# A vision tower on one core: the transposed values leave PSUM through ScalarE, under a new order of all steps

## The chip, the core and the metric

The kernel runs on one core of a Trainium2 chip. The metric is the device time of one execution in microseconds; several executions are timed and their median is compared. The core has five engines that work side by side, each through its own queue in order: TensorE (PE in the profile, its weight loads PEld), VectorE (DVE), ScalarE (ACT), GpSimd (POOL) and SyncE (SP, which only issues transfers here). They wait for each other through semaphores.

## What is computed

The input is 64 images of 3 x 96 x 96. The reference, cut to what matters:

```
h = tokens(x)                  # 36 patches of 16x16x3, layernorm, linear to 256, layernorm, + position; a class token: 37 tokens
h = h + attn0(layernorm(h))    # 16 heads of 16, rotary position on q and k, causal softmax
h = h + ffn(layernorm(h))      # 256 -> 1024 -> 256, inputs quantised to 8 bits, weights to -1/0/1,
                               # between them a convolution over 3 neighbouring tokens and silu
h = h + attn1(layernorm(h))    # 16 heads of 16, a learned relative bias on the scores, softmax
h = h + moe(layernorm(h))      # 16 experts 256 -> 512 -> 256 with gelu, the 2 best per token, weighted; + its own input
```

All of it is float32 at the boundaries; the quantised products run in bfloat16, which holds their integers exactly.

## The kernel before

The program has three parts. `setup_embed` builds the tokens and stores them in device memory. `tower` runs the two attention layers and the feed-forward layer between them. `experts` gathers tokens by expert, 52 tiles of 128, and runs the expert layers. In between, `routing` picks two experts for each token: VectorE computes the destinations, and POOL writes 48 small scatters to device memory (line 365).

The tower takes 8 images at a time (296 tokens). There are two contexts, a and b, each with its own buffers and its own four of the eight PSUM banks, and each goes through four iterations. An iteration has five stages: project0, attend0, ffn, project1, attend1. In a project stage the normalised tokens are transposed and multiplied to queries, keys and values; in layer 0 TensorE also rotates queries and keys, and VectorE multiplies by the sine and adds (lines 980 and 987). `spread_keys` (line 993) lays the keys out by head with a mask.

An attend stage goes over four pairs of images. For a pair, TensorE computes the scores (`scores`, line 1464) into banks 0 and 1; VectorE takes each row's maximum and subtracts it (`max_and_shift`, lines 1010 and 1012); ScalarE takes the exponential (`exponent`, line 1314); TensorE transposes the probabilities (`transpose_prob`, line 1477) into banks 2 and 3; ScalarE copies them to SBUF (`evacuate_prob`, line 1320); TensorE multiplies them with the values (`weigh_values`, line 1489); VectorE divides (`divide`, lines 1019 and 1023); TensorE transposes the result (`transpose_y`, line 1498), ScalarE copies it (line 1328), and TensorE applies the output projection (line 1506).

Ahead of the pairs the values of the whole stage are brought into the layout that `weigh_values` needs. ScalarE lays them out by head (`value_rows`, line 1308), and TensorE transposes them in four steps (`value_transposes`, line 1442), each into bank 2 or 3 of the context in turn. In four steps VectorE copies the result out of PSUM into the tile `t_v` (`values`, line 1000): 111 partitions by 512 elements, which leave in runs of 16 because every head's 16 values are followed by a column of ones. The third transposing step waits for the first copy, the fourth for the second, and the first `transpose_prob` of the stage waits for the last copy, since it writes into the same banks.

The feed-forward stage is, for VectorE, the longest: it quantises the input, scales the hidden layer (line 1059), adds the left and the right neighbour for 8 blocks (lines 1068 and 1075), takes the column maximum (1083 to 1088), quantises (1111 and 1115) and adds to the tokens with statistics for the next layer norm (1121, 964, 972). POOL computes the inverse deviation of each layer norm (`power`, lines 1220 to 1227) and a few sums.

What sets the order: each program of an engine is written as a generator that yields between steps, one generator for context a, one for b, one for the routing (c) and one for the embedding (d). A string per engine in `ORDER` says letter by letter whose next step is issued. The engines' queues are in order, so a step that waits holds up every step behind it on that engine, of the other context too. SP has no such string: it loads context by context, and stores results as they come.

Of the kernel before, what the change touches and what calls it, by code (L numbers as in the profile page):

```python
# [27 lines left out]
ACT = mybir.ActivationFunctionType  # L28
# [10 lines left out]
H, DH = 16, 16  # L39
# [27 lines left out]
GK = GH * T  # L67
# [18 lines left out]
class Bag:  # L86
# [2 lines left out]

ORDER = {  # L90
    "vector": (
        "dddddddddddddddddddddddddddddddadddadabaabbbbbbaaababbababbbaaabbbaaabbaabbaababbbabaaababbbabba"
        "bbabababaababaabbabbbabaaaaaabaaaabbbaaabbbaabbaabbaaaabaabbbabbaaaaaaaababbbbbbbbbaaabbbaaabbba"
        "abbaabbbaaaababbbabaaabababaabbaaabbababaababaababbbbbbabbbbaaabbbaaabbaabbaabbbbabbaaabaabbabbb"
        "bbbbaaaaaaaaabbbaaabbbaaabbaabbaababbbabaaababbabaabaabaaabaabababbaaaabababbbbbbababbbaabbbaaab"
        "baabbaababbbabaaabaabcbbababbabbabaaaababbbaaabbbaaabbaabbaacbccacbbbabaaababbbabbaabaabbaabcbab"
        "abaaabaababaaabccbcbaaaabaaacbbbaabbbaabbabbaaababbbaccbccccccccbccccccccccc"),
    "gpsimd": (
        "ddddddddddddddddddddddddddabbabbbaabaababbaaaababbaaaabbabbbabababbbababbbabbaaaaabaabbababaabaa"
        "ababbabbbaaacbcccbcccccccccccccccccccccccccccccccaabbccccccccccccc"),  # L100
    "scalar": (
        "dddddddaaaaaabbbbbbbbaababbaabbbaaabbbaaabbaabababbbbaabbababbbaabaabaaaabbbbababbaaaaaabaababba"
        "aabbbaaabbaababbaabaaabaabbabbbabbabbaaabbbaaabbbabbababaabababaaaabbababababaaabbabbbbaaaababab"
        "abbbbbabbabaabbbaaabbbaababbaabbabbbabbbaaaaabaabaaabbbaabbbaaabbbaaabbaabababbbaabababaaaabbaaa"
        "abbbbaaaaababaabbbbbbbbbaaabbbaaabbbaaabbaababbabaabbbabacabaabababbabaabbbaaabbbaaabbaabababbbb"
        "aabbabaabaaabbbabaaaaaaaababaabbabbbbaabaaabbaaabbbaabbbabbaabcbbc"),
    "tensor": (
        "dddddddddddddddddddddddddddaaaaaaababbbbbbbbabbaabbabaabbbaaabbbaababbabaababbabaababbabaababaab"
        "bbbbabbaaaaaabbaabbbbabaabaabbbbabaaaaaababaabbaaabbbaaabbabaababbabaaababaaabababbbbabaabaaaaba"
        "ababaabbbbbbbbababaabbbaaabbbaaabbabaababbabababbbababaaabababbaaaaabaabbbbbabbbaaaaababbabbaaaa"  # L110
        "babbbbbbababbababbaaabbbaababbabaababbbababbbababaaaababbabbbbbabbaabbaaaaaaaabababbaabbabaaabbb"
        "aababbabaababbabaababbabaababaabbbbbabaabaaaababaaaaaabbbabbaaaaababbbbbabbabbabbbaaabbbaababbab"
        "aababbabaababbabaababaabbabaabbbbaaaabbababaabababbabababbaaabbbaababbabaababbabaababbabaababaab"
        "bbbabbaaaabbabaaabababaabacabaaaaabababababaaabbbaabbabbbaaaabbabaababbabaababbababbbbababbcbc"),
}


# [715 lines left out]
def tower(nc, ctx, sem, k, h0, base_d, xn_d, tags_d, sig, embed):  # L833
# [20 lines left out]
    for s in range(CTX):  # L854
        c = Bag()
# [51 lines left out]
    def wait(eng, c, it, name, n):  # L907

        eng.wait_ge(c.sem[name], it * SIGNALS[name] + n)
# [45 lines left out]
    def vector_program(v):  # L955
# [39 lines left out]
                                     k.head_mask[:, o:o + 1], None, ALU.mult)  # L995
            kd.then_inc(c.sem["keys"], 1)

        def values(c, it, l, q):
            wait(v, c, it, "vt_mm", 4 * l + q + 1)
            v.tensor_copy(c.v[:, 2 * q:2 * q + 2, :, 0:DH],  # L1000
                          c.ps[0:GK, 2 + q % 2, :].rearrange("p (i h n) -> p i h n", i=2, h=H))\
                .then_inc(c.sem["values"], 1)

        def max_and_shift(c, it, q):
            wait(v, c, it, "score_mm", q + 1)
            if q > 1:
# [126 lines left out]
        def stage(name, c, it):  # L1133
# [39 lines left out]
            for p in range(-2, NPAIR):  # L1173
                if p + 2 < NPAIR:
                    yield
                    max_and_shift(c, it, NPAIR * l + p + 2)
                if p < 0:
                    for q in (2 * p + 4, 2 * p + 5):
                        yield
                        values(c, it, l, q)  # L1180
                else:
                    yield
                    divide(c, it, NPAIR * l + p)
            for j in range(J):
# [93 lines left out]
    def scalar_program(a):  # L1278
# [23 lines left out]
        def value_rows(c, it, l):  # L1302

            for f in range(2):
# [4 lines left out]
                                      bias=k.attn[l].vbm[:, f, r:r + 1], scale=k.feat_mask[:, f, r:r + 1])  # L1309
                vr.then_inc(c.sem["v_ev"], 1)  # L1310

        def exponent(c, it, q):
            wait(a, c, it, "shifted", q + 1)
            a.activation(c.sc2[0:PR, q % 2, :], c.sc2[0:PR, q % 2, :], ACT.Exp).then_inc(c.sem["prob"], 1)  # L1314
# [41 lines left out]
        def stage(name, c, it):  # L1356
# [12 lines left out]
            for p in range(-2, NPAIR):  # L1369
                q = NPAIR * l + p  # L1370
                if p >= 0:
                    yield
                    evacuate_prob(c, it, q)
                    yield
                    evacuate_y(c, it, q)
                if p + 2 < NPAIR:
                    yield
                    exponent(c, it, q + 2)
# [659 lines left out]
```

## Time and profile before

| | |
|---|---|
| median of the runs shown (3) | 1099.29 us (1095.28 to 1099.31) |
| profiled execution | 1095.85 us |
| its span | 1094.1 us, 18335 instructions |
| PE busy | 818.6 us, 75% of the span |
| DVE busy | 695.3 us, 64% |
| ACT busy | 453.3 us, 41% |
| POOL busy | 308.8 us, 28% |
| chain of waits that ended last | PE 43%, DVE 27%, POOL 8%, issue 7%, ACT 7%, DMA 5% |

The busy times are of one profiled execution, and add up stages of very different kinds: the embedding up to about 115 us of the span, the tower to about 829, the routing to about 861, and then the experts. The chain of waits follows the work that ended last back from the end, from each instruction to what released it.

### The profile page before, as it was taken

Reading aid. Unit: us, or ns where it says so; the run is one execution under the profiler, and the core shown is the slowest. Engines: PE = TensorE matmul, PEld = TensorE weight load, DVE = VectorE, ACT = ScalarE, POOL = GpSimd, SP = SyncE. Lnnn points to the kernel's source line nnn. Section 1 sums busy time; section 2 is a strip of 40 time slices with the busy share of each in tenths; the row PEclk is TensorE's granted clock in tenths of the full one; section 3 lists DMA queues with packets and bytes.
Section 4 is the critical chain, followed back from the end, with each engine's and each line's share of the span. In section 5 each row is a group of like instructions: output and inputs, shape, how many; then the busy total and the mean of one; then the engine's idle time right before and its main releaser. Section 6 shows DMA issues by size and latency. Waiting matters only on the chain.

```text
span 1094.1 us, 18335 instructions
## 1 busy us (share of the span) xinstructions
PE 818.6 (75%) x6591; PEld 674.9 (62%) x6591; DVE 695.3 (64%) x1526; ACT 453.3 (41%) x1030; POOL 308.8 (28%) x374
## 2 busy tenths in 40 slices
PE   7694677379989359989629988736992598999990
PEld 6583456267767247767427765626672587999990
DVE  2588395977495886577787649898757232333334
ACT  1220334736544646444465444471630243444440
POOL 1343221020240001160102051102766343555540
PEclk9796699679999659989858989966995698999995
DMA  9731000000020000020000010000005886222227
GB/s 305 217 94 41 26 23 2 1 1 1 3 66 1 1 1 1 2 67 2 1 0 1 2 45 1 1 0 1 2 18 185 278 284 217 71 71 73 74 59 276
DMA packets 48562, 68.83 MB, mean 63 GB/s; under 512 B 9679, under 2 KB 37183, under 8 KB 48075
## 3 DMA queue, kind: packets, MB, share of 16 engines
q1 hardware_dynamic: 33949, 46.06, 13.0%
q0 software_dynamic: 6576, 13.79, 4.1%
q10 hardware_dynamic: 7950, 7.82, 2.2%
q8 instruction: 55, 0.90, 0.3%
q14 instruction: 32, 0.26, 0.1%
HBM read 50.67 MB, written 17.34 MB: 62 GB/s over the span
## 4 chain that ended last, share of the span: by engine, by line
PE 43%; DVE 27%; POOL 8%; issue 7%; ACT 7%; DMA 5%; ACTq 2%; SPq 0%; DVEq 0%; POOLq 0%
PE ps L1765 8%; PE ps L1778 7%; PE ps L1409 6%; PE ps L1489 5%; POOL tags_d L365 4%; PE ps L1506 3%; PE ps L1477 3%; DVE t_v L1000 3%; DMA mx<-xn_d,x_rows 2%; ACTq L640 2%; DVE t_mx L1010 2%; PE ps L1464 2%; PE ps L1402 2%; DVE t_region L1068 2%; ACT t_xh L1285 2%
## 5 line engine op out<-in xcount | busy, mean ns | idle before, releaser
L1220 POOL TENSOR_TENSOR t_var<-t_mv,eps 99x3 f32<-99x3 f32 x32 | 6.2, 194 | 521.7 <-DVE t_mv L972 521.3
L1409 PE MATMUL ps<-t_xt,attn_w 128*128 128x296 f32 x384 | 112.5, 447 | 8.8 <-DVE t_region L980 7.1
L1765 PE MATMUL ps<-mxt,mw 128*128 128x128 f32 x832 | 104.7, 281 | 0.0
L1409 PEld LDWEIGHTS ps<-t_xt,attn_w 128*128 128x128 f32 x384 | 77.1, 207 | 37.9 <-DVE t_region L980 9.0
L1765 PEld LDWEIGHTS ps<-mxt,mw 128*128 128x128 f32 x832 | 100.4, 197 | 0.1
L1778 PE MATMUL ps<-ew,mht 128*128 x416 | 99.1, 382 | 0.7 <-ACT mht L1800 0.7
L1778 PEld LDWEIGHTS ps<-ew,mht 128*128 128x128 f32 x416 | 75.8, 192 | 9.3 <-issue 0.9
L1727 POOL DMA_INDIRECT weighted_d<-mo,to_rows x52 | 54.0, 1039 | 95.7 <-ACT mo L1808 93.4
L1800 ACT ACTIVATE mht<-ps,tile_b 128x128 f32<-128x128 f32 x208 | 59.4, 369 | 48.3 <-PE ps L1765 48.3
L1489 PEld LDWEIGHTS ps<-t_v,t_pt 111*64 111x64 f32 (+1 forms) x1536 | 71.2, 125 | 11.7 <-issue 6.1
L1489 PE MATMUL ps<-t_v,t_pt 111*64 111x51 f32 (+3 forms) x1536 | 76.9, 214 | 0.5
L1320 ACT ACTIVATE t_pt<-ps 111x404 f32<-111x404 f32 (+1 forms) x128 | 46.8, 421 | 67.2 <-PE ps L1477 67.2
L1885 DVE COPY mw<-ew 128x1024 f32 x52 | 36.3, 698 | 57.7 <-issue 48.1
L1285 ACT ACTIVATE t_xh<-t_h,t_shift,t_rstd 99x256 f32<-99x256 f32 x72 | 38.0, 590 | 80.0 <-POOL t_shift L1227 79.9
L1899 DVE TENSOR_TENSOR mob<-ps,eb_all 128x256 f32<-128x256 f32 x52 | 22.1, 425 | 74.3 <-PE ps L1778 74.3
L1010 DVE TENSOR_REDUCE t_mx<-ps 101x16 f32<-101x592 f32 x64 | 49.3, 770 | 21.3 <-PE ps L1464 21.0
L1308 ACT ACTIVATE t_region<-ps,attn_vbm,feat_mask 128x296 f32<-128x296 f32 x96 | 49.2, 608 | 26.3 <-PE ps L1409 26.3
L1314 ACT ACTIVATE t_sc<-t_sc 101x592 f32<-101x592 f32 x64 | 43.6, 692 | 39.7 <-DVE t_sc L1012 39.6
L1477 PE MATMUL ps<-ident,t_sc 101*111 101x101 f32 x384 | 51.9, 272 | 10.2 <-DVE t_v L1000 8.3
L993 DVE TENSOR_SCALAR t_region<-t_region,head_mask 128x592 f32<-128x592 f32 x64 | 42.1, 723 | 26.6 <-ACT t_region L1299 26.5
L1709 POOL DMA_INDIRECT mx<-xn_d,x_rows x52 | 50.1, 964 | 20.3 <-issue 15.2
L1808 ACT ACTIVATE mo<-mob,pair_weight 128x256 f32<-128x256 f32 x52 | 26.4, 508 | 68.3 <-DVE mob L1899 68.3
(249 smaller groups left out, 1802.3 us busy)
## 6 DMA issues: line engine op xcount, KB each, us to landing
ew<-in_W SPq DMA_DIRECT2D x32, 512.0 KB
x<-in_x SPq DMA_DIRECT2D x6, 1152.0 KB, 8.0
t_h_in<-tokens_d SPq DMA_DIRECT2D x8, 297.0 KB
xn_d<-t_xh SPq DMA_DIRECT2D x8, 297.0 KB
base<-base_d SPq DMA_DIRECT2D x1, 2368.0 KB, 11.7
ew<-weighted_d SPq DMA_DIRECT2D x8, 296.0 KB, 7.2
ew<-weighted_d ACTq DMA_DIRECT2D x8, 296.0 KB, 7.9
out<-base ACTq DMA_DIRECT2D x8, 296.0 KB, 7.1
```

The source lines that it names most:

```text
L1010: v.tensor_reduce(mx, scores, AX.X, ALU.max).then_inc(c.sem["row_max"], 1)
L1285: a.activation(c.xh2[n % 2][:, j, :], h[:, j, :], ACT.Identity, bias=c.shift2[:, n % 2, j:j + 1], scale=c.rstd2[:, n % 2, j:j + 1]).then_i ...
L1308: vr = a.activation(c.vr[:, f, :, r, :], c.ps[:, 2 + f, 0:NT].rearrange(images, i=NI), ACT.Identity, bias=k.attn[l].vbm[:, f, r:r + 1], sc ...
L1320: pt = a.activation(c.pt[:, g:g + n, 0:PR], src, ACT.Copy)
L1409: mm = t.matmul(c.ps[:, bank, 0:NT], w[:, which, i, P * f:P * f + P], c.xt[:, i, 0:NT], start=(i == 0), stop=(i == 1))
L1477: tr = t.transpose(c.ps[0:GK, 2 + g // 4, PR * (g % 4):PR * (g % 4 + 1)], c.sc2[0:PR, q % 2, group_col(g):group_col(g) + GK], k.ident[0:PR ...
L1489: mm = t.matmul(c.ps[64 * i:64 * i + m, 3, Y0 + DV * h:Y0 + DV * (h + n)], c.pt[:, g, 64 * i:64 * i + m], c.v[:, 2 * (q % NPAIR) + i, h:h ...
L1709: g.indirect_dma_start(xb[i % XB][:, :], None, xn_d, bass.IndirectOffsetOnAxis(ap=x_rows[:, i:i + 1], axis=0)).then_inc(x_in[i % XB].sem, 16)
L1727: g.indirect_dma_start(weighted_d, bass.IndirectOffsetOnAxis(ap=to_rows[:, i:i + 1], axis=0), c.o[:, :], None).then_inc(c.o_out.sem, 16)
L1765: mm = t.matmul(c.ps[:, 1, P * m:P * m + P], c.w1[:, f, P * m:P * m + P], c.xt[:, f, :], start=(f == 0), stop=(f == 1))
L1778: mm = t.matmul(c.ps[:, 3, 0:D], c.ht[:, f, :], ew2[:, bass.ds(e, 1), f, :].rearrange("p o n -> p (o n)"), start=(f == 0), stop=(f == EH / ...
L1800: h = a.activation(c.ht[:, m, :], c.ps[:, 1, P * m:P * m + P], ACT.Gelu, bias=tile_b1[:, m, i:i + 1])
```

## The change

The four copies of `values` move from the VectorE program to the ScalarE program, as a copy activation. In the VectorE string's attend stage their steps are gone; in ScalarE's they stand ahead of the exponentials of the first two pairs, two ahead of each. In the first iteration the ScalarE copy also waits for a count that VectorE raises while it clears buffers at the start of the tower, since `t_v` lies where the embedding kept its data. The transposes, the banks and the waits of TensorE are the same.

All four `ORDER` strings are new. VectorE's has 492 letters instead of 556, ScalarE's 514 instead of 450 (64 steps moved), the others have the same letters in another order.

```
     "gpsimd": (
-        "ddddddddddddddddddddddddddabbabbbbaabaababbaaaababbaaaabbabbbabababbbababbbabbaaaaabaabbababaabaa"
-        "ababbabbbaaacbcccbcccccccccccccccccccccccccccccccaabbccccccccccccc"),
+        "ddddddddddddddddddddddadddaaadabbabbbbbababaaaaaaababbaabbbbbbababbaaaaaaabbababbbbbabbaaaaaaabab"
+        "abbbbbbabbababcccccccccccccccccccccccccccccaccaccbccbccccccccccccc"),
     "tensor": (
-        "dddddddddddddddddddddddddddaaaaaaababbbbbbbbabbaabbabaabbbaaabbbaababbabaababbabaababbabaababaab"
+        "dddddddddddddddddddddddddddaaaaaaaaaaaaaaaaaaaaabaababababababbabbaaabbababbbbbbbaaaaabbbabbbabab"
...
```

Read against the steps that the generators yield, this is what the other context has issued on VectorE between the first and the last step of a feed-forward stage (steps by the other's stage):

| stage | before | after |
|---|---|---|
| a, ffn of iteration 0 | 18 ffn | 9 attend0, 1 ffn |
| b, ffn of iteration 0 | 13 ffn | 3 ffn, 1 project1, 4 attend1 |
| a, ffn of iteration 1 | 13 ffn | 9 project0, 7 attend0 |
| b, ffn of iteration 1 | 18 ffn | 1 project1, 7 attend1 |
| a, ffn of iteration 2 | 12 ffn | 9 project0, 7 attend0 |
| b, ffn of iteration 2 | 19 ffn | 1 project1, 6 attend1 |
| a, ffn of iteration 3 | 15 ffn | 9 attend0, 3 ffn |
| b, ffn of iteration 3 | 19 ffn | 6 ffn, 1 project1, 1 attend1 |

Outside the feed-forward stage a context has 34 VectorE steps in an iteration of the new order (11 project0, 11 attend0, 1 project1, 11 attend1). In the TensorE string b's first step stands behind 7 steps of a before and behind 21 after; the 21st is the transpose of the first pair's output. In POOL's string 35 scatters (letter c) stand ahead of a's last normalisation before, 29 after; after, two more stand behind it, then a's last sum, two more, and b's last normalisation. In VectorE's string the two steps that give the first 36 scatters their indices stood around the last steps of b's last feed-forward stage and a's second pair's scores; after, they stand behind b's last feed-forward step and one `max_and_shift` of a.

The rest of the diff:

```
-        def values(c, it, l, q):
-            wait(v, c, it, "vt_mm", 4 * l + q + 1)
-            v.tensor_copy(c.v[:, 2 * q:2 * q + 2, :, 0:DH],
-                          c.ps[0:GK, 2 + q % 2, :].rearrange("p (i h n) -> p i h n", i=2, h=H))\
-                .then_inc(c.sem["values"], 1)
...
-                if p < 0:
-                    for q in (2 * p + 4, 2 * p + 5):
-                        yield
-                        values(c, it, l, q)
-                else:
+                if p >= 0:
                     yield
                     divide(c, it, NPAIR * l + p)
...
+        def values(c, it, l, q):
+            wait(a, c, it, "vt_mm", 4 * l + q + 1)
+            if it == 0:
+                wait(a, c, it, "base_stored", 32)
+            a.activation(c.v[:, 2 * q:2 * q + 2, :, 0:DH],
+                         c.ps[0:GK, 2 + q % 2, :].rearrange("p (i h n) -> p i h n", i=2, h=H), ACT.Copy)\
+                .then_inc(c.sem["values"], 1)
...
                     evacuate_y(c, it, q)
+                else:
+                    for n in (2 * p + 4, 2 * p + 5):
+                        yield
+                        values(c, it, l, n)
                 if p + 2 < NPAIR:
                     yield
                     exponent(c, it, q + 2)
```

## Rows read from the trace of the kernel before

**Rows 1.** The 40 slices of the page: busy tenths, and the granted clock

```profile
PE   7694677379989359989629988736992598999990
DVE  2588395977495886577787649898757232333334
PEclk9796699679999659989858989966995698999995
```

**Rows 2.** Stretches: start:end, length, busy of PE, PEld, DVE, ACT, POOL, clock, DMA, GB/s

```profile
188.40:241.70 53.30, 25.26 (x135) 20.35 (x136) 48.67 (x103) 28.02 (x55) 4.75 (x9) 0.65 0.00 1
241.70:358.10 116.40, 103.54 (x1073) 79.52 (x1071) 77.86 (x162) 58.58 (x128) 23.75 (x37) 1.00 0.05 17
358.10:412.40 54.30, 26.47 (x135) 21.70 (x136) 47.70 (x103) 27.99 (x55) 3.11 (x8) 0.62 0.00 1
...
764.70:829.20 64.50, 55.42 (x550) 43.34 (x548) 41.27 (x103) 30.77 (x66) 45.14 (x51) 0.90 0.07 15
...
861.30:1094.10 232.80, 199.25 (x1349) 183.97 (x1347) 86.06 (x170) 87.03 (x261) 99.27 (x99) 0.93 0.45 148
```

**Rows 3.** Groups by line and shape, 150 to 830 us: busy us, mean ns | idle

```profile
L1012 DVE TENSOR_TENSOR t_sc<-ps,t_mx 101x592 f32<-101x592 f32 x64 | 49.6, 775 | 2.2
L1010 DVE TENSOR_REDUCE t_mx<-ps 101x16 f32<-101x592 f32 x64 | 49.3, 770 | 21.3 <-PE ps L1464 21.0
L1314 ACT ACTIVATE t_sc<-t_sc 101x592 f32<-101x592 f32 x64 | 43.6, 692 | 39.7 <-DVE t_sc L1012 39.6
L1320 ACT ACTIVATE t_pt<-ps 111x404 f32<-111x404 f32 x64 | 32.5, 508 | 67.2 <-PE ps L1477 67.2
L1000 DVE COPY t_v<-ps 111x512 f32<-111x512 f32 x64 | 41.1, 682 | 3.6 <-PE ps L1442 3.5
...
L1320 ACT ACTIVATE t_pt<-ps 111x202 f32<-111x202 f32 x64 | 21.4, 335 | 0.0
```

**Rows 4.** Who waited for tile t_v: us, times

```profile
  PE ps L1477: 8.3, 8
...
  PE ps L1442: 1.3, 4
```

**Rows 5.** Timeline of TensorE, 110 to 166 us: start, length, what

```profile
115.24 1.48 PE L1402 MATMUL ps<-ident,t_xh 99*128 99x99 f32 x6 [21.75 <-ACT t_xh L1285]
117.48 5.80 PE L1409 MATMUL ps<-t_xt,attn_w 128*128 128x296 f32 x16 [0.76 <-ACT t_xt L1290]
...
128.09 1.49 PE L1402 MATMUL ps<-ident,t_xh 99*128 99x99 f32 x6 [3.81 <-ACT t_xh L1285]
...
138.86 4.15 PE L1409 MATMUL ps<-t_xt,attn_w 128*128 128x296 f32 x16
...
163.74 0.39 PE L1498 MATMUL ps<-ident,t_y 101*128 101x101 f32 x2
```

**Rows 6.** Timeline of POOL around the last normalisations

```profile
811.43 0.98 POOL L365 DMA_INDIRECT tags_d<-tags,dest  x1 [0.30 <-issue]
812.43 0.21 POOL L1220 TENSOR_TENSOR t_var<-t_mv,eps 99x3 f32<-99x3 f32 x1
...
815.73 1.81 POOL L1238 TENSOR_TENSOR t_qf<-t_h,t_xh 99x768 f32<-99x768 f32 x1 [1.70 <-ACT t_xh L1285]
822.28 0.19 POOL L1220 TENSOR_TENSOR t_var<-t_mv,eps 99x3 f32<-99x3 f32 x1 [4.74 <-DVE t_mv L972]
```

**Rows 7.** Timeline of VectorE: b's last feed-forward statistics, b's last router logits

```profile
764.35 0.31 DVE L972 BATCH_NORM_AGGREGATE t_mv<-t_st 99x2 f32<-99x6 f32 x3
...
829.17 0.21 DVE L1129 TENSOR_TENSOR logits<-ps,br 99x48 f32<-99x48 f32 x1 [0.32 <-PE ps L1598]
```

**Rows 8.** Stretches of 15 us, columns as in rows 2

```profile
310.00:325.00 15.00, 11.89 (x104) 8.79 (x102) 14.90 (x24) 5.95 (x11) 3.95 (x4) 1.00 0.25 82
...
370.00:385.00 15.00, 2.15 (x10) 0.87 (x8) 14.38 (x29) 11.76 (x24) 0.00 (x0) 0.61 0.00 1
...
475.00:490.00 15.00, 11.98 (x51) 8.42 (x53) 14.37 (x22) 6.41 (x13) 10.24 (x8) 0.86 0.29 91
```

More of the change, by code:

```diff
@@ L91 @@
     "vector": (
[L92 to L96, printed above, removed]
@@ L97 @@
-        "abaaabaababaaabccbcbaaaabaaacbbbaabbbaabbabbaaababbbaccbccccccccbccccccccccc"),
+        "dddddddddddddddddddddddddddddaddddadaaaaaaaaadaabbaaaababbbbbbbbaaabababbaaabbaaaabaaaababbabaab"
+        "aaabbbbbbbbabbabbbbabbaabbaaabaabaaabbbaaaaaaaaaaabbaaabaabbbabbaaaababbbbbbbbbabaabaabbaaababaa"
+        "abaaaaaabbbbbaabbabaabbbbaabbbbbabbbbbbaaaaababaaaaaaaababbababaabaabbbabbaaaababbbbbbbbabaabaab"
+        "aaabbaaababaaaabaabbbbbabbbabbabbbaabbbababbbbbbaaaabaababaaaaaaaaabbaabbaabaabbbabbaaabcccccbbb"
@@ L98 @@
+        "bbbbbbabcbabbaabbaaabaacaabbabbaabaaababaabbbbbbbbbababbbbbbaccabcabababbabbaaababbbacbccccccccc"
+        "bccccccccccc"),
     "gpsimd": (
-        "ddddddddddddddddddddddddddabbabbbaabaababbaaaababbaaaabbabbbabababbbababbbabbaaaaabaabbababaabaa"
-        "ababbabbbaaacbcccbcccccccccccccccccccccccccccccccaabbccccccccccccc"),
+        "ddddddddddddddddddddddadddaaadabbabbbbababaaaaaaababbaabbbbbbababbaaaaaaabbababbbbbabbaaaaaaabab"
+        "abbbbbbabbababcccccccccccccccccccccccccccccaccaccbccbccccccccccccc"),
@@ L101 @@
     "scalar": (
[L102 to L106, printed above, removed]
@@ L107 @@
-    "tensor": (
-        "dddddddddddddddddddddddddddaaaaaaababbbbbbbbabbaabbabaabbbaaabbbaababbabaababbabaababbabaababaab"
[L109 to L114, printed above, removed]
+        "dddddddaaaaaaaaaaaaaaabaababbababaaabbabbbbbabbaaababbaabbaabaaababbbbbbbabbabbaaababbbaaaaaaaaa"
@@ new lines @@
+        "aaabbabaabababbbabbbbbabaabaaaaabbaabaaaaabaabbaaabbaaabaabbabbabbbbaabbaabbbbbaabbaabbbaaaabbbb"
+        "bbaabaaaaaabbaabaaabaabbabbaabbbbaaaaababbbabbaaabbababaabbbbbaabaabaabaaabbbaaabbaaabaabbabbabb"
+        "bbaaaabbaabbbabbabbaaababbbbbbbabaaabaaabbbbabaabbaaabaabbbabaaaaaababbbbbabbabbaaababbbaaabaaaa"
+        "baabbaaabbbaaabbaaabaabbbacbbbbbbbbbbbabbbaababbabbaabaabbaaababbbbbbbabababbbbaaaaaaaaaaababbbb"
+        "bbbabbababbbbaababbaabbbabbaabcbbc"),
+    "tensor": (
+        "dddddddddddddddddddddddddddaaaaaaaaaaaaaaaaaaaaabaababababababbabbaaabbababbbbbbbaaaaabbabbbabab"
+        "abbbbbababaaabbbbbabbbbaaaaaaababaaaabaaabbaaaababaababababaababbabbbbbabaabaaaaaaaabaabbaaabaaa"
+        "babaababaababbabaababaaaabababbbbbbbbbababababbabbbabaaabbbbbbbbbababbabaabbbaaaaaaabaabbaaaabbb"
+        "aabaaabbaaaaababaabbbaaababbbbabababaaabbaaaaabbbbabababaababaabaababbabaababbabaababaaaabababbb"
+        "bbbbbbaaababababbabbbababbbbbababbbabababbbbabaaaaaabbbbbbaaaaababbaaaaaababaaabbbaaaababbbbabab"
+        "bbbabbaabaaaaaaabaaabbaaabaababbaababbabaababbabaababaaaababbabbbbbbbbbbbbbbbbbbbaaabbbbaabaabbb"
+        "aabbbbbbaabbbaabbbbababaaaaaababaaaaabbbcababbbbbbabbabababbbabababaabbabaabababbabbbbababbcbc"),
```

## The prediction

> **What bounds the kernel now.** I read the 40 slices first, to see where no engine is full. Between slice 5 and slice 29 TensorE falls four times to 2 or 3 tenths, each time while VectorE is at 8 or 9 and the granted clock drops to 5 or 6 tenths [rows 1]. That is the transformer tower with its four iterations, so next I cut the tower at those dips [rows 2]. In a feed-forward stretch (358.1 to 412.4, 54.3 us) VectorE is busy 47.70 us, 88%, TensorE 26.47 at clock 0.62. In the attention stretch before it (116.4 us) TensorE is busy 103.54 us, 89%, at clock 1.00, and VectorE only 77.86, 67%. An iteration is the pair, 170.7 us. So two engines take turns at being the limit, because both contexts are in the same stage at the same time: the old VectorE string has both contexts in the feed-forward stage side by side, in every iteration. ScalarE is at half load in both kinds of stretch. After the tower comes a routing tail, up to 861.3, and then the experts (232.8 us, TensorE 199.25), which the change does not touch and which begin when the last router logits are known; they move as a block.
>
> **The change, part by part.** *The copies.* 64 VectorE copies of 682 ns go, 41 to 44 us in all, 16 of them in each iteration, all in attention stretches [rows 3]. On ScalarE the nearest rows are its plain copies out of the same banks: 404 columns in 508 ns and 202 in 335 ns, so 0.86 ns a column, and 512 columns come to 508 + 108 x 0.86 = 600 ns (estimate). The output here is cut into runs of 16; the bounds are 508 ns, the shorter copy, and 692 ns, the exponential over 592 columns. I take 600: 16 x 0.60 = 9.6 us more on ScalarE in an iteration, which stands at 58.58 + 27.99 of 170.7 us [rows 2, 3]. It lies beside other work; without that cover it costs those 9.6 us an iteration. What waits behind a copy on ScalarE is the exponential of the same pair and whatever the other context has next. The added wait of the first iteration is on a clearing step that VectorE issues before its rope work, so it is over before any copy: nothing. What the copies cost today is what TensorE idles for them: 8.3 us ahead of the probability transposes and 1.3 us ahead of the value transposes in the whole span [rows 4]. That is the upper bound of the move by itself, 9.6 us; the lower bound is 0, if the other context's work comes late there instead. I take 5.
>
> The Trainium skill, "Perfetto Trace Analysis", section Optimizing Scalar/DVE Operations, says that offloading from VectorE to ScalarE may make sense where VectorE is saturated. VectorE is at 67% where these copies stand, so by that rule the term is 0 and the sum 5 us smaller; the idle time of rows 4 says that a wait is there all the same.
>
> *The order.* Counting the letters against the steps that the programs yield, the new order gives context a a lead of about a stage. In the old VectorE string 12 to 19 feed-forward steps of the other context lie inside each feed-forward stage; in the new one, in the middle iterations, 9 project and 7 attention steps of b lie inside a's, and 1 project and 6 or 7 attention steps of a inside b's. Per iteration that hides 23 or 24 of a context's 34 VectorE steps outside the feed-forward stage under feed-forward work, among them the long ones; I take 0.8 of a context's work, between 0.7 by count and 1. The other context's share stays in a shorter attention stretch, paced as now.
>
> Worked on rows 2: a context's half of an attention stretch is 58.2 us of time and 38.9 us of VectorE, less 8 copies, 33.5. Hidden: 0.8 x 58.2 = 46.6 us leave the attention stretch. The feed-forward stretches of a and b, now one after the other, need 47.7 + 0.8 x 33.5 = 74.5 us of VectorE. At 85% use, somewhat under the 88% of today since two unlike chains now meet in one in-order queue, that is 87.6 us instead of 54.3. Net: 46.6 - 33.3 = 13.3 us per iteration. A lone feed-forward chain allows it: all VectorE and ScalarE work of one context end to end is (47.70 + 27.99)/2 = 37.8 us, twice that 75.7. The interleaving holds for a and b in iterations 0 to 2 and mostly for a in the last, where b's is overlapped by little: 3.25 iterations, 43 us. Bounds: at 89% use and a share of 1, 21.3 us an iteration, 69; at 75% use, 1.6, 5; below that a loss.
>
> *The start.* Context b's first transpose now comes at 128.09, 13 us behind a's [rows 5]. In the new TensorE string 21 steps of a stand ahead of it, to the first transpose of its attention output; today that one runs at 163.74, with b's work in between. Alone, a's chain from 123 (the rope) to there is four sine products, four sums, the key spread, one max-and-shift (0.77 + 0.78 us, [rows 3]), exponential, transposes, copy and divide: about 18 us with the durations of the lines, so b starts near 141. I take 13 us lost; bounds 0 (a's lead is used later) and 35.6 (163.74).
>
> *The tail.* SP's loads keep their order and data; what matters is POOL. 48 scatters run there, one per 1.28 us (0.98 and 0.30 issue). Today 35 stand before a's last normalisation, whose statistics POOL takes up at 812.43 with no idle time noted, straight behind the last of them [rows 6]. From the end of b's last feed-forward stage, 764.35, to b's last router logits, 829.17, it is 64.8 us [rows 7]. In the new strings the scatters' indices come behind that same end plus one max-and-shift (1.55 us) and the routing steps (about 2.3), then 29 scatters (37.1), a's power, two scatters, its sum and two more (8.6), and b's power; from b's power (822.28) to its logits it is 6.9 us. That makes 56.4 us: 8.4 less. If the attention work ends later than POOL it is 0. I take 5.
>
> Sum: 43 + 5 - 13 + 5 = 40 us less than the profiled execution's 1095.85: 1055.9. The median of the runs shown, 1099.29, is 3.4 us above that execution: 1059.
>
> **The rivals.** *Full overlap.* Use of 89% and a share of 1: 69 + 9.6 - 13 + 8 = 74 less, 1025. For it: both kinds of stretch reach 88 to 89% now. Against: there the two contexts run the same kind of work with one clear bottleneck.
>
> *The clock stays low.* With TensorE fed by one attention chain in the feed-forward stretches its busy share would be about (26.5 x 0.62 + 41.4)/87.6 = 66%. Today's 15 us windows: 14% busy, clock 0.61; 79 and 80%, clock 1.00 and 0.86 [rows 8]. 16 projection matmuls take 5.80 us in the cool start and 4.15 later [rows 5], 1.4 times. If the hidden attention work runs at 1.2 GHz, TensorE needs 26.5 + 41.4 x 1.4 = 84.5 us, 95 at 89%: net 5.9 us an iteration, 19 in all, 16 with the other terms: 1083.
>
> On this the Trainium skill, "TensorE: Matmul & The Clock Gate", section HAM oscillation, says that gaps between batches of matmuls bring the array back to the lower clock again and again, which speaks against the change; by it this rival's 1083 is the time. The windows at 79 and 80% speak against that so far.
>
> *Slower: the two contexts hold each other up in the VectorE queue.* An attention pair comes to VectorE twice, max-and-shift and divide, and the queue is in order. If a divide stands in the string ahead of feed-forward steps and its matmuls are late, the feed-forward chain waits, and the reverse; the string was fixed without knowing the wait. It decides at 76% use of VectorE in those stretches: 74.5/0.76 = 98.0, net 2.8 us an iteration, 9 in all, just the start's loss less the move. At 70% it is 106.4: 5.6 us lost per iteration, 18, with the start 31 less the move's 5: 1095.85 + 26 + 3.4 = 1125. For it: two chains of two or three engines each, and only two contexts to fill gaps. Against: the lone chain of 37.8 us has 6 us of slack in each 43.8.
>
> *No change* is the same at 75 to 77%: about 1097.
>
> **How the numbers follow.** Forecast (1040 to 1085 around it): 0.50. Full overlap: 0.10. Low clock: 0.12. No change: 0.10. Slower: 0.18. A measurement of this kernel can tell about 0.5% from no change, 5.5 us. So faster 0.72, same 0.10, slower 0.18. The range of 8 in 10 takes in full overlap's edge, the low clock, no change and the lighter part of slower: 1024 to 1112. The forecast's own range is 1040 to 1085.
>
> **What would show it.** Right: the four dips of TensorE in the 40 slices become shallower, VectorE is over 80% in them, an iteration lasts about 157 us; 64 ScalarE copies near 600 ns; b's first transpose near 141; a's last power follows a scatter at once, and b's logits come about 60 us after b's last feed-forward stage. Wrong: iterations of 170 us or more with VectorE waiting for attention matmuls inside the feed-forward stage; a clock of 0.6 in those stretches; a's last normalisation waiting many us for POOL.

## The result, and the profile after

The changed kernel takes 1061.63 us (median of four runs, 1059.85 to 1064.15) against 1099.30 of the kernel before on the same chip. The ratio is 0.9659, 95% interval 0.9617 to 0.9700: 37.7 us less, where 40 were forecast. The profiled execution took 1064.15 us, its span is 1062.4. One execution of the kernel with extra ScalarE work, below, took 1954.11 us, in a slow state of the chip, and is left out of its median. Two terms of the sum missed by more than 10 us in opposite directions, and the reason behind the sum, that the order pays and the copies' move hardly matters, did not stand up.

The page of the changed kernel: busy time of the engines, then the 40 slices that answer to [rows 1].

```profile
PE 844.6 (79%) x6591; PEld 687.9 (65%) x6591; DVE 643.2 (61%) x1462; ACT 486.5 (46%) x1098; POOL 306.7 (29%) x374
...
PE   7695797678998678997868997677961798999990
DVE  2588756874548685658675669787555232333334
PEclk9797896789889887999697998768975899999995
```

The deep dips are gone: between slice 5 and slice 29 TensorE never falls below 6, where it fell to 2 or 3 before. ScalarE got 33 us, VectorE lost 52, of which the copies are 41 [rows 3].

Stretches of the changed kernel, columns as in [rows 2]: attention of the second iteration, then the feed-forward stage of a, then that of b; below them one whole iteration, from b's last feed-forward statistics to the next such.

```profile
415.00:478.00 63.00, 59.10 (x593) 45.96 (x592) 36.73 (x92) 37.35 (x82) 18.55 (x32) 0.97 0.08 23
478.00:525.80 47.80, 37.82 (x289) 29.09 (x288) 38.09 (x77) 27.85 (x56) 5.16 (x5) 0.79 0.03 11
525.80:575.80 50.00, 37.12 (x308) 28.75 (x307) 36.45 (x80) 29.47 (x58) 2.79 (x8) 0.83 0.00 1
...
414.71:575.46 160.75, 134.27 (x1193) 104.09 (x1191) 111.23 (x246) 94.67 (x195) 26.50 (x45) 0.87 0.04 13
```

This iteration is 160.8 us, forecast were 157. Between b's last feed-forward statistics (241.34, 412.07, 583.80 and 764.35 before; 239.04, 414.71, 575.46 and 734.59 now) the three iterations took 170.7, 171.7 and 180.6 us and take 175.7, 160.8 and 159.1: the first of them is 5.0 us longer, the second 11.0 shorter, the last 21.4. The two contexts' feed-forward stages stand one behind the other, 97.8 us long, and in them VectorE is busy 74.5 us: the work is as forecast, the use is 76%, not 85%. The attention stretch is 63.0 us, TensorE busy 94% of it.

The copies on ScalarE (count, then shortest, median and longest in ns), and who waited for their tile (us, times); it answers to [rows 3, 4].

```profile
L1307 ACT ACTIVATE t_v<-ps x64: 571/596/636, 120.1 to 754.9; 111x512 f32<-111x512 f32 x64
...
  PE ps L1480: 5.3, 3
  PEld ps L1445: 4.1, 11
  PE ps L1445: 1.5, 6
```

The start on TensorE, where [rows 5] had 115.24 and 128.09, and the tail on VectorE, where [rows 7] had 764.35 and 829.17: a's and b's first transposes, b's last feed-forward statistics, b's last router logits.

```profile
102.24 1.49 PE L1405 MATMUL ps<-ident,t_xh 99*128 99x99 f32 x6 [10.00 <-ACT t_xh L1276]
...
129.91 1.20 PE L1405 MATMUL ps<-ident,t_xh 99*128 99x99 f32 x6
```

```profile
734.59 0.31 DVE L973 BATCH_NORM_AGGREGATE t_mv<-t_st 99x2 f32<-99x6 f32 x3
...
797.50 0.21 DVE L1124 TENSOR_TENSOR logits<-ps,br 99x48 f32<-99x48 f32 x1 [0.59 <-PE ps L1601]
```

b's first transposes come 1.8 us later than before, not 13, because a starts 13 us earlier: in GpSimd's new string a's first power stands ahead of the last four embedding steps. From the end of the tower's feed-forward work to the last logits it is 62.9 us, 1.9 less than before.

### The profile page after: what moved, and what is told of

It reads as the page before. It is cut to its first block, busy times and chain, and to the rows that moved or that the text cites. A ratio compares the mean times of both kernels' runs of the same rounds, so it can differ in the third digit from the quotient of the medians.

```text
span 1062.4 us, 18353 instructions
## 1 busy us (share of the span) xinstructions
PE 844.6 (79%) x6591; PEld 687.9 (65%) x6591; DVE 643.2 (61%) x1462; ACT 486.5 (46%) x1098; POOL 306.7 (29%) x374
## 4 chain that ended last, share of the span: by engine, by line
PE 47%; DVE 20%; ACT 11%; POOL 7%; issue 6%; DMA 5%; ACTq 2%; SPq 0%; DVEq 0%; POOLq 0%
PE ps L1768 7%; PE ps L1781 7%; PE ps L1412 7%; PE ps L1492 4%; POOL tags_d L366 3%; PE ps L1509 3%; DMA mx<-xn_d,x_rows 3%; PE ps L1480 3%; ACT t_xh L1276 2%; ACTq L641 2%; PE ps L1467 2%; ACT t_region L1349 2%; ACT t_region L1353 2%; PE ps L1555 2%; PE ps L1445 2%
## 5 line engine op out<-in xcount | busy, mean ns | idle before, releaser
L1412 PE MATMUL ps<-t_xt,attn_w 128*128 128x296 f32 x384 | 120.4, 464 | 10.2 <-ACT t_region L1290 4.4
L1492 PEld LDWEIGHTS ps<-t_v,t_pt 111*64 111x64 f32 (+1 forms) x1536 | 79.0, 136 | 21.6 <-issue 19.3
L1492 PE MATMUL ps<-t_v,t_pt 111*64 111x51 f32 (+3 forms) x1536 | 84.7, 225 | 4.2 <-ACT t_pt L1319 3.8
L1480 PE MATMUL ps<-ident,t_sc 101*111 101x101 f32 x384 | 58.2, 295 | 27.5 <-ACT t_yt L1327 22.0
L1480 PEld LDWEIGHTS ps<-ident,t_sc 101*111 101x111 f32 x384 | 49.3, 200 | 35.8 <-issue 34.4
L1509 PE MATMUL ps<-attn_w,t_yt 128*99 128x256 f32 x192 | 59.4, 439 | 1.8 <-ACT t_yt L1327 1.8
L1712 POOL DMA_INDIRECT mx<-xn_d,x_rows x52 | 50.2, 965 | 20.8 <-issue 15.2
L1299 ACT ACTIVATE t_region<-ps,attn_vbm,feat_mask 128x296 f32<-128x296 f32 x96 | 49.1, 603 | 15.4 <-PE ps L1412 15.4
L1327 ACT ACTIVATE t_yt<-ps 128x148 f32<-128x148 f32 x64 | 18.6, 291 | 81.3 <-PE ps L1501 81.1
```

Of the source, the lines that this page charges most:

```text
L1299: vr = a.activation(c.vr[:, f, :, r, :], c.ps[:, 2 + f, 0:NT].rearrange(images, i=NI), ACT.Identity, bias=k.attn[l].vbm[:, f, r:r + 1], sc ...
L1412: mm = t.matmul(c.ps[:, bank, 0:NT], w[:, which, i, P * f:P * f + P], c.xt[:, i, 0:NT], start=(i == 0), stop=(i == 1))
L1480: tr = t.transpose(c.ps[0:GK, 2 + g // 4, PR * (g % 4):PR * (g % 4 + 1)], c.sc2[0:PR, q % 2, group_col(g):group_col(g) + GK], k.ident[0:PR ...
L1492: mm = t.matmul(c.ps[64 * i:64 * i + m, 3, Y0 + DV * h:Y0 + DV * (h + n)], c.pt[:, g, 64 * i:64 * i + m], c.v[:, 2 * (q % NPAIR) + i, h:h ...
L1509: mm = t.matmul(c.ps[0:R, j, 0:D], c.yt[:, f, R * j:R * j + R], k.attn[l].w[:, 3, f, :], start=(f == 0), stop=(f == 1), skip_group_check=True)
L1712: g.indirect_dma_start(xb[i % XB][:, :], None, xn_d, bass.IndirectOffsetOnAxis(ap=x_rows[:, i:i + 1], axis=0)).then_inc(x_in[i % XB].sem, 16)
```

## The experiments

In all of them the ratio is to the kernel before, run beside it; differences between two variants are of their medians, and the intervals of the ratios make each median uncertain by 2 to 6 us. Where copies or other steps are put into a string, they stand where their inputs are ready by the durations of the rows.

### The two halves of the change, each alone

**The move alone**, with the old order.

```
 "scalar": the 64 copies put into the old string     "vector": the 64 copies taken out
```

> The copies are on ScalarE, all four strings of order are those of the kernel before; only the 64 copies are put into ScalarE's string, each where its transposes are ready. Theory 1 (the order pays, the move by itself is small): the term of 5 us of the prediction, bounds 0 and 9.6, so 1090 to 1099 with 1094 the likeliest, iterations near 169 us. Theory 2 (the 43 us of VectorE that the move frees are what pays): most of the gain of 37.7 us is here already, 1062 to 1075. A result above 1099 would say that the copies hold up ScalarE's own steps.

Measured: 1087.14 us, ratio 0.9908 (0.9878 to 0.9939), 10 us less than before. That is a little above the bounds set for the move (0 to 9.6), not their middle, and below the first theory's 1090 to 1099; it is far from what the second theory wanted. An iteration falls from 170.7 to 168.3 us.

**The order alone**, with the copies on VectorE.

```
 strings of the changed kernel; "scalar": copies taken out; "vector": copies put in
-a.activation(c.v[...], c.ps[...], ACT.Copy)
+v.tensor_copy(c.v[...], c.ps[...])
```

> The copies stay on VectorE, all strings of order are those of the changed kernel; the copies are taken out of ScalarE's string and put into VectorE's, each where its transposes are ready. Theory 1: the loss against the changed kernel is the move's 5 us, at most 9.6, so 1067 to 1071. Theory 2: the order needs the freed VectorE time. 16 copies of 0.68 us are 10.9 us of VectorE in an iteration, which at the 76% use that the changed kernel's feed-forward stretches have is 14.3 us of time, if all of them lie there; over 3.25 iterations 47 us, so 1099 to 1108 and no gain is left without the move. A result midway, 1075 to 1090, says that the two parts need each other.

Measured: 1114.58 us, ratio 1.0150 (1.0121 to 1.0178). The new order without the move is *slower* than the kernel before by 17 us, and 53 slower than the changed kernel. My theory that the order pays by itself falls here. The second theory's price of 47 us is nearer, but with the first experiment it falls too: the same move is worth 10 us in one order and 53 in the other. The two parts of the change pay only together.

Who waited for the copies' tile in this kernel:

```profile
  PE ps L1481: 41.0, 15
  PEld ps L1446: 13.9, 14
  PE ps L1446: 10.7, 13
```

TensorE idles 51.7 us in its matmuls for copies, against 6.8 in the changed kernel and 9.6 before [rows 4]. One such wait, and what VectorE does in it, after a feed-forward step that began at 354.67:

```profile
358.01 0.80 PE L1481 MATMUL ps<-ident,t_sc 101*111 101x101 f32 x6 [3.34 <-DVE t_v L1004]
```

```profile
355.09 0.77 DVE L1014 TENSOR_REDUCE t_mx<-ps 101x16 f32<-101x592 f32 x1
355.89 0.78 DVE L1016 TENSOR_TENSOR t_sc<-ps,t_mx 101x592 f32<-101x592 f32 x1
356.58 1.28 DVE L1004 COPY t_v<-ps 111x512 f32<-111x512 f32 x2
```

### Is it VectorE's time, or the wait in its queue?

**Extra VectorE work that nobody waits for**, at the places where the last kernel had its copies.

```
+v.tensor_reduce(k.idle4[0:GK, n:n + 1], k.sin[0:GK, 0:32].unsqueeze(1).broadcast_to([GK, 16, 32]), AX.XY, ALU.max)
```

> The changed kernel with its copies on ScalarE, and beside them 64 maxima over 512 columns on VectorE that nobody waits for and that wait for nobody, at the very places in VectorE's string where e2_order_only has its copies; about 690 ns each by the maxima over 592 and 768 columns (770 and 952 ns). They are extra work and change no output. Theory A (in the new order VectorE's time itself is the bound, each us of it costs about one): e2's loss comes back without any wait for a copy, 1109 to 1118. Theory B (e2 lost because TensorE waits for copies that stand behind feed-forward steps in VectorE's queue, 41.0 + 10.7 us there against 6.8 us in the changed kernel): the maxima fill VectorE's gaps, 1062 to 1080.

Measured: 1082.92 us, ratio 0.9863 (0.9809 to 0.9916), 21 us above the changed kernel. The operations took 676 ns each, 43.3 us. So it is neither theory by itself: a microsecond of VectorE's time costs half a microsecond, and the larger part of the 53 us needs the wait.

**Extra ScalarE work that nobody waits for**, one copy behind each copy.

```
 values(c, it, l, n)
+load_only(c, it, 4 * l + n)      # a.activation(k.idle, k.sin broadcast to 512 columns, ACT.Copy)
```

> The changed kernel, with 64 extra copies over 512 columns on ScalarE, one behind each copy of the transposed values, that nobody waits for; they change no output. About 0.6 us each, 38 us in all. From e5_vector_load 43 us of idle VectorE work cost 21 us, 0.5 for one. In e7_keys_scalar VectorE lost 17 us of work (worth 8) and ScalarE got 25, and the time rose by 14: 0.9 for one on ScalarE. If ScalarE's time is the tighter of the two in the new order: 30 to 36 us more, 1091 to 1098. If e7 lost by the place of its step alone (value rows and everything behind them wait for the spread): at most 19 more, 1062 to 1081.

Measured: 1070.41 us, ratio 0.9780 (0.9731 to 0.9828), 9 us above the changed kernel by the medians and 13 by the two ratios. 64 x 629 ns are 40 us: 0.2 to 0.3 for one. ScalarE's time is the cheaper of the two in the new order. It is not a pure price of time: TensorE's wait for the copies of the values, which now share ScalarE with this work, is 18.0 us here against 6.8.

That gives the 53 us of the order alone a sum. VectorE's time for the copies costs 21 and ScalarE's time saved gives back 9; the rest, 41 us, is the wait, and the trace has 51.7 - 6.8 = 44.9 us more of it on TensorE. What TensorE waits through is not the other context's feed-forward work. Laid over VectorE's instructions, the 51 us are filled by the copies themselves (26.9 us) and by max-and-shift (22.2); all other steps together have 7, and neighbouring steps overlap a little. Nor do the copies start later: 2.3 us behind their transposes on the mean before, 2.5 here. On VectorE max-and-shift and the two copies behind it follow one another, on ScalarE the copies can run beside max-and-shift. In the old order the same steps follow one another, but no wait for a copy is longer than 1.2 us: both contexts are in the attention stage there, and TensorE has matmuls of the other one to do. This split takes the two prices as they were measured by work that nobody waits for, and adds them; it is an account, not a separate measurement.

**The same extra VectorE work in the old order**, on top of the move alone.

```
 e1_move_only
+load_only(c, it, 4 * l + q)      # 64 maxima where the old VectorE string had the copies
```

> e1_move_only (old order, copies on ScalarE) with the 64 maxima of e5_vector_load on VectorE at the places where the kernel before has its copies. If the 10 us that the move brings in the old order are VectorE's time: they are gone again, 1095 to 1100. If they are the wait of the transposes for a copy in VectorE's queue: 1085 to 1090, and VectorE's time in the old order's attention stretches is free.

Measured: 1114.80 us, ratio 1.0157 (1.0118 to 1.0195): 28 us above the move alone and slower than the kernel before, whose VectorE does as much and whose ScalarE does less. Neither expectation held. A part can be read. Two stretches of 5 us in the second iteration, columns as in [rows 2], of this kernel and of the move alone:

```profile
270.00:275.00 5.00, 5.00 (x43) 3.90 (x43) 2.01 (x4) 1.61 (x4) 0.00 (x0) 0.50 0.00 0
280.00:285.00 5.00, 5.00 (x36) 3.99 (x35) 1.46 (x3) 1.32 (x3) 0.00 (x0) 0.50 0.00 0
```

```profile
270.00:275.00 5.00, 5.00 (x72) 4.04 (x67) 3.33 (x7) 2.46 (x7) 0.00 (x0) 1.00 0.01 3
280.00:285.00 5.00, 4.56 (x60) 3.59 (x58) 3.42 (x10) 0.88 (x4) 0.00 (x0) 1.00 0.01 3
```

The granted clock is at the lower level, 1.2 GHz, in the one and at 2.4 in the other, with 43 and 72 matmuls in the first 5 us; from 262 or 263 to the next statistics it is 33.0 us in the one and 23.4 in the other, for 295 and 292 matmuls. The rest is spread: of the 31 us between the two profiled executions 20.0 are there by b's last feed-forward statistics (776.66 and 756.67), 25.3 by b's last logits (848.06 and 822.73), 27.0 by the gather of the tags (870.18 and 843.23), and 4 come after it, where the two kernels do the same. So the price of VectorE's time in the old order stays open.

### The start

**The changed kernel with the old start**, and **the kernel before with the new start**.

```
 e3_late_start   "gpsimd": "d...daddd..." -> "d...dddda..."  (all embedding steps ahead of a's first power)
 e4_old_early    "gpsimd": the reverse edit in the kernel before
```

> The changed kernel, with all steps of the first stage on GpSimd (the embedding) ahead of context a's first power, as in the kernel before; in the changed kernel the last four stand behind it and a's first transposes come about 13 us earlier. Theory 1: then the loss at the start that the prediction took comes up: a's first transposes near 115, b's near 141, and the whole about 11 us longer, 1070 to 1075. Theory 3 (the start does not matter, the first iteration has room): 1060 to 1064.

> The kernel before, with one edit: context a's first power ahead of the last four embedding steps on GpSimd, as in the changed kernel. Theory 1: the old order has both contexts side by side and is paced by the later one, b, whose first transposes at 128 do not move, so 0 to 4 us gained, 1095 to 1099. Theory 3b (the earlier start by itself is worth its 13 us): 1086 to 1089.

Measured: 1070.12 us, ratio 0.9748 (0.9708 to 0.9788), for the first, 8.5 us above the changed kernel; 1098.26 us, ratio 1.0015 (0.9994 to 1.0036), for the second, no difference. The early start is worth nothing in the old order and 8.5 us in the new one, where b follows a. TensorE's timeline of the first of the two:

```profile
114.68 1.48 PE L1409 MATMUL ps<-ident,t_xh 99*128 99x99 f32 x6 [21.52 <-ACT t_xh L1280]
...
139.97 0.69 PE L1409 MATMUL ps<-ident,t_xh 99*128 99x99 f32 x6
```

With a at 114.68, b's first transposes come at 139.97, as the prediction's chain said (near 141). The chain was right and its first link was read wrongly.

### Does less on VectorE, or on ScalarE, give more?

**The key spread on ScalarE**: of the second attention layer, then of both.

```
-kd = v.tensor_scalar(c.kd[...], c.rn[...], k.head_mask[:, o:o + 1], None, ALU.mult)
+kd = a.activation(c.kd[...], c.rn[...], ACT.Copy, scale=k.head_mask[:, o:o + 1])
```

> The changed kernel with the key spread of the second attention layer on ScalarE, right behind the evacuation of the keys: 32 instructions of 0.53 us, 17 us, leave VectorE, and 32 of about 0.69 us (as the exponential over 592 columns), 22 us, come onto ScalarE. All strings stay, but for the step that VectorE no longer has. Theory A: 17 us of VectorE less are worth 17 to 19 us, 1043 to 1046. Theory C (ScalarE's queue is as much in the way): 1058 to 1075.

> As e7_keys_scalar, and the first layer's key spread on ScalarE too, behind its value rows: 30 us less on VectorE in all, 44 us more on ScalarE, whose exponential and copies then stand behind a spread that waits for the rope sums. Theory A: 1029 to 1035. Theory C: the first layer's spreads hold up ScalarE's queue, so that it is slower than e7_keys_scalar, 1060 to 1085.

Measured: 1076.04 us, ratio 0.9799 (0.9762 to 0.9836), 14 us above the changed kernel; 1110.45 us, ratio 1.0115 (1.0064 to 1.0166), 49 above. By the two prices of the load kernels the first should have come out even (17 x 0.5 less, 25 x 0.2 to 0.3 more; the spreads took 785 ns, not 690). So it looks like the place in a queue again: the scores wait for the spreads, and ScalarE's next steps (the value rows in the second layer, the copies in the first) stand behind four of them in a row. The group of the first matmuls of the scores in the kernel with both layers moved; their wait names several semaphores, and the profile puts it down to issue:

```profile
L1472 PE MATMUL ps<-score_bias,ident 111*101 111x296 bf16 x128 | 30.9, 327 | 40.3 <-issue 37.0 <-DVE t_sc L1010 3.1
```

In the changed kernel that idle time is 6.4 us.

**No change of function tables**: Silu replaced by a copy, so this kernel leaves the activation function out.

```
-a.activation(c.a[:, m, 0:NT], c.a[:, m, 0:NT], ACT.Silu)
+a.activation(c.a[:, m, 0:NT], c.a[:, m, 0:NT], ACT.Copy)
```

> The changed kernel with Silu replaced by a plain copy on ScalarE, so that part of the computation is left out (the activation function of the feed-forward stage) and ScalarE need not change its function table there: 12 table loads of 1283 ns go, 15.4 us of ScalarE. Theory A (VectorE's time is the bound): the loads lie beside VectorE's work, 1058 to 1063. Theory C (the lone feed-forward chain waits for ScalarE's silu block, and the other context's evacuations stand behind it): half or more of it comes off the end, 1046 to 1054.

Measured: 1053.84 us, ratio 0.9602 (0.9556 to 0.9648), 8 us less than the changed kernel by the medians, 6 by the two ratios, whose intervals overlap. The operation itself takes 437 ns in both; what goes is the loads, of which the changed kernel's trace has these beside the ones at the ends:

```profile
L1349 ACT ACT_TABLE_LOAD x6 | 7.7, 1283 | 0.1
L1313 ACT ACT_TABLE_LOAD x6 | 7.7, 1283 | 0.1
```

15.4 us of loads, and 6 to 8 come off the time: TensorE's wait for the attention outputs (the copies into t_yt) falls from 22.0 to 16.2 us. In those 22.0 us ScalarE is at the silu block (silu, magnitude and loads) for 15. The old order, with both contexts in the stage together, needs four and four of these loads.

### Two tries at a better version

**Another order for the same code**, worked out from the rows' durations at the full clock.

```
 ORDER: single steps moved past steps of the other context, in all four strings
```

> The code of the changed kernel, with single steps of its four strings moved past a few steps of the other context (55 of 492 letters differ on VectorE, 102 of 514 on ScalarE, 142 of 670 on TensorE, 30 of 162 on GpSimd); what is hidden in each feed-forward stage on VectorE is the same, but three steps fewer waits were the aim: no step ahead of another that is ready sooner. If the lone chain's round trips, and not either engine's load, are what keeps VectorE at 76%: 1035 to 1055. If load is what binds: 1058 to 1070.

Measured: 1068.57 us, ratio 0.9738 (0.9703 to 0.9774), 7 us slower. The waits moved: TensorE's wait for the divided outputs rose from 20.8 to 26.2 us, that of its probability transposes for the copies from 5.3 to 8.2. By b's last feed-forward statistics (744.58) the kernel is 10.0 us behind the changed one, by b's last logits (797.57 against 797.50) level with it. GpSimd's first and last scatter and the gather of the tags:

```profile
748.35 1.23 POOL L370 DMA_INDIRECT tags_d<-tags,dest  x1 [1.82 <-DVE dest L335]
...
818.61 0.98 POOL L370 DMA_INDIRECT tags_d<-tags,dest  x1 [0.30 <-issue]
826.39 0.96 POOL L1721 DMA_INDIRECT base<-tags_d,bucket_of  x1 [6.80 <-DMA tags_d<-tags,dest]
```

In the changed kernel these are at 740.84, 810.91 and 816.84. From the first scatter to the last it is 70 us in both, so the last attention stage's 10 us were lost again behind GpSimd's scatters. This run does not decide between the two readings, since the new order may be worse for a reason of its own.

**The first batch's scatters earlier.**

```
-k.route.bank = [b_.ps[:, 1, :], a_.ps[:, 3, :], a_.ps[:, 0, :]]
+k.route.bank = [a_.ps[:, 1, :], a_.ps[:, 3, :], a_.ps[:, 0, :]]
```

> The changed kernel with one edit to the routing tail: the ranks of the first batch of tokens are counted in a bank of context a, free once a's last feed-forward products are scaled, and no longer in a bank of b; so GpSimd's 36 scatters of that batch can start inside b's last feed-forward stage and not at its end (740.84 in the changed kernel). Steps of the last iteration alone are moved in the strings to fit (11 letters differ on GpSimd, 16 to 20 on each other engine). If GpSimd is the bound between b's last feed-forward stage and the last scatter (48 scatters of 1.28 us are 61 us, from 740.84 to 811.9 are 71): up to 10 us less, 1050 to 1056. If the last attention stage is paced by its own chain and GpSimd has slack: 1060 to 1063. If the scatters now stand in front of b's powers: 1064 to 1072.

Measured: 1062.86 us, ratio 0.9682 (0.9655 to 0.9708): no gain. b's last logits do come 7.5 us earlier, at 790.00. GpSimd's timeline of this kernel, from there on:

```profile
768.65 0.98 POOL L370 DMA_INDIRECT tags_d<-tags,dest  x1 [0.30 <-issue]
773.86 0.19 POOL L1215 TENSOR_TENSOR t_var<-t_mv,eps 99x3 f32<-99x3 f32 x1 [4.23 <-DVE t_mv L977]
...
781.84 0.20 POOL L1215 TENSOR_TENSOR t_var<-t_mv,eps 99x3 f32<-99x3 f32 x1 [6.39 <-DVE t_mv L977]
...
787.11 1.05 POOL L370 DMA_INDIRECT tags_d<-tags,dest  x1 [0.21 <-issue]
...
808.85 0.98 POOL L370 DMA_INDIRECT tags_d<-tags,dest  x1 [0.30 <-issue]
816.57 0.96 POOL L1721 DMA_INDIRECT base<-tags_d,bucket_of  x1 [6.74 <-DMA tags_d<-tags,dest]
```

In its order four scatters of the first batch still stood behind b's power. GpSimd waits for a's and b's statistics from 769.6 to 773.9 and from 775.4 to 781.8 with them undone, and afterwards issues 16 scatters up to 809.8; the gather of the tags starts at 816.57, in the changed kernel at 816.84. What the attention stage gained was given back in one engine's queue. A version that beats the changed kernel was not found.

## Why the prediction was right, and where it was not

**Copies, cost of one.** 600 ns forecast, 596 measured. Right.

**Copies, worth of the move: 5 us.** Mis-sized, and wrong in kind. In the old order it is 10 us, just above the upper bound; in the new order 53. The prediction read the wait for copies from a trace in which both contexts are in the attention stage, and then moved the copies into feed-forward stretches, where TensorE has no second attention chain to cover the wait. Of VectorE's queue there it counted the time (8 copies off 38.9 us) but not the wait. The rival that it called "the two contexts hold each other up in the VectorE queue" has the sign of what the order alone does, but not its mechanism: what holds TensorE up there is one context's own max-and-shift and copies in a row, neither the divide nor the other context's steps that the rival names. VectorE's wait for the matmuls ahead of the divide is 51.4 us there, 52.2 before and 47.5 in the changed kernel. Taking the copies off VectorE is what keeps the changed kernel out of it. Load does not tell the good moves from the bad: VectorE is busy 67% in the old attention stretch and 76% in the new feed-forward stretches; there the copies' move gained 10 and 53 us, and the key spread's in the new order cost 14 and 49. The Trainium skill, "Perfetto Trace Analysis", section Optimizing Scalar/DVE Operations, says that offloading to ScalarE may make sense where VectorE is saturated. These shares bear it out neither way.

**Interleaving: 43 us.** Mis-sized: 29.8 us by the ends of b's last feed-forward stage (764.35 and 734.59), 31.6 with the late start taken out, and that holds the move's worth too, so 31.6 stand against 48. In the term itself two numbers missed. VectorE's use in the feed-forward stretches is 76%, not 85%: 97.8 us instead of 87.6. The lone chain's round trips show there, ScalarE's among them: TensorE waits 22.0 us for t_yt, 15 of them at silu blocks, and table loads cost 6 to 8 us over the run. That these waits account for all of the missing use is not shown. Against that, the attention stretch is 63.0 us, not 69.8, since TensorE is busy 94% of it. At 76% the prediction's own formula gave 2.8 us an iteration; measured are 9.1 on the average, the move's part included (three iterations take 523.0 us before and 495.6 after). The average hides what the stages did. By the end of b's first feed-forward stage 2.3 us were gained, 4.1 with the late start taken out, and then -5.0, 11.0 and 21.4; the prediction took 13.3 for each of the first three and a quarter of that for the last. In the last iteration VectorE was busy 136.1 us before and is 116.1 now, of which the copies are 10.9. What else shortened it was not traced.

**VectorE's work.** A term that was missing. Nothing was taken off VectorE but the copies, yet it has more gone than these. The key spread and the rope sum's key part of the two kernels, by line, from the end of b's first feed-forward stage to the end of its last, three iterations (busy us, mean ns):

```profile
L993 DVE TENSOR_SCALAR t_region<-t_region,head_mask 128x592 f32<-128x592 f32 x48 | 33.0, 752 | 20.4 <-ACT t_region L1299 20.3
L987 DVE TENSOR_TENSOR t_region<-t_region 128x296 f32<-128x296 f32 x12 | 9.5, 821 | 0.0
```

```profile
L994 DVE TENSOR_SCALAR t_region<-t_region,head_mask 128x592 f32<-128x592 f32 x48 | 22.9, 541 | 8.7 <-ACT t_region L1290 8.5
L988 DVE TENSOR_TENSOR t_region<-t_region 128x296 f32<-128x296 f32 x12 | 5.0, 455 | 0.0
```

The same instructions take 14.6 us less. It is the order's doing and not the move's: over the whole run a key spread takes 723 ns before and 731 with the move alone, 538 with the order alone and 536 in the changed kernel. In the new order they seldom fall beside GpSimd's work (below).

**Start: 13 us lost.** Mis-sized: 1.8. The term measured b's delay from a start at 115.24 and did not read GpSimd's string, in which a's first power is moved past four embedding steps. The experiment with the old start confirms both, the delay and what hides it.

**Tail: 5 us.** 1.9. a's last power still follows a scatter at once, as forecast:

```profile
740.84 1.23 POOL L366 DMA_INDIRECT tags_d<-tags,dest  x1 [0.38 <-DVE dest L331]
...
778.50 0.21 POOL L1211 TENSOR_TENSOR t_var<-t_mv,eps 99x3 f32<-99x3 f32 x1
...
788.56 0.19 POOL L1211 TENSOR_TENSOR t_var<-t_mv,eps 99x3 f32<-99x3 f32 x1 [1.61 <-DVE t_mv L973]
```

The chain that gave 56.4 us was short at three links. The first scatter comes 6.3 us behind b's statistics, not 3.9; from a's power to b's it is 10.1, not 8.6; and from b's power to its logits 8.9, not 6.9. And when the scatters were moved out of the way, in the last experiment, b's logits came 7.5 us earlier in an attention stage whose order was changed too, and the end did not move: behind the logits stand the scatters of the last batches.

**The sum.** 31.6 - 1.8 + 1.9 is 31.7 us, the difference of the two profiled executions (1095.85 and 1064.15); the medians differ by 37.7. Against the profiled execution the forecast of 40 was 8 too large, and it was no further off since a gain too large by 16 met a loss too large by 11. That is luck. The 6 us between 31.7 and the medians' 37.7 are the scatter of single executions. The rival of a low clock was met in part: in the feed-forward stretches the granted clock is 0.79 and 0.83 here, 0.62 before [rows 2]. The Trainium skill, "TensorE: Matmul & The Clock Gate", section HAM oscillation, says that gaps between batches of matmuls bring the array back to the lower clock again and again. The trace is between the two levels.

## What to carry to other kernels

When two chains share in-order engines, price a moved instruction by what stands around it in the new order and by whether the engine that waits for it has other work there, and not by the wait that the old trace shows: the same 64 copies were worth 10 us and 53. A half of a paired change may lose by itself, so test both halves before saying which one pays. And read every engine's string at the seams: one step moved ahead of four on an engine that is 29% busy was worth 8.5 us.

## What the hardware showed

VectorE stands still beside GpSimd in some instructions. GpSimd and then VectorE of the kernel before, in the same 12 us:

```profile
308.48 2.03 POOL L1233 TENSOR_TENSOR t_hb<-t_h_in,attn_ob 99x768 f32<-99x768 f32 x1
310.48 1.48 POOL L1244 TENSOR_TENSOR t_region<-t_region,cos 128x296 f32<-128x296 f32 x2
311.93 2.02 POOL L1233 TENSOR_TENSOR t_hb<-t_h_in,attn_ob 99x768 f32<-99x768 f32 x1
```

```profile
307.89 6.83 DVE L993 TENSOR_SCALAR t_region<-t_region,head_mask 128x592 f32<-128x592 f32 x4
...
317.75 1.84 DVE L993 TENSOR_SCALAR t_region<-t_region,head_mask 128x592 f32<-128x592 f32 x4
```

Four key spreads take 6.83 us beside GpSimd's bias adds and rope products, and 1.84 us when it has nothing to do; single ones run from 511 to 3521 ns. Of the run's 64 spreads ten took over 0.9 us, and all ten began while a GpSimd instruction ran. The Trainium skill, "SBUF — State Buffer", section SBUF: two separate sides, says that VectorE, in a two-port mode or with two inputs from SBUF, and GpSimd share a pair of ports under an exclusive lock, and that whoever comes second blocks for the whole of the other's instruction. The trace agrees and goes further: the longest of the four began during the bias add of 2.03 us and ended after the two rope products behind it, and 3521 - 511 = 3.0 us is longer than any one of these. No run here took the collision away by itself; that it is the cause rests on the times standing side by side.

A spell at the lower clock made a stage longer: in the old order with extra VectorE work TensorE's clock stood at the lower level from 270 to 285 us, where the same order without that work kept the higher one. Ahead of it TensorE was busy 3.37 of 5 us there and 3.78 of 5 here (260 to 265), and the stage took 9.6 us longer for as many matmuls. Why the clock fell there is not shown, nor that the extra work did it.
